# Second stage: expert rows scaled and added four per unit, a tile's sum kept in its bank

### What is the reference?

```python
x = jnp.einsum('nd,nhkd->nhk', q_tok, w_down)      # w_down, w_up: gathered rows
x = jax.nn.gelu(x)
vals = x * jax.nn.softmax(best_s, axis=-1)
out = jnp.einsum('nhk,nhkd->nd', vals, w_up)       # 64 rows of 128 values per token
```

### Which lines change?

Scaling and adding of a group are spread over four units, four rows in each (ScalarE did eight in each of two units, TensorE sixteen in one). The sum of a tile's 64 rows stays in the bank U over its four groups, and VectorE copies it to `up_sum` once, at the start of a unit ("first"), in place of a copy and three additions. The semaphore `group_added`, counted per group by VectorE, becomes `tile_added`, counted per tile.

```diff
-        def walk(b, par, tasks, pieces, own=None):
+        def walk(b, par, tasks, pieces, own=None, first=()):
...
-                    if task == "piece":
-                        for step, shift, f in pieces:
+                    if task in ("piece", "first"):
+                        for step, shift, f in (pieces if task == "piece" else first):
...
-            def add_up(y, _):
+            def add_up(y, i):
                 q, g = divmod(y, GROUPS)
 
                 def f(s, par):
-                    group = GROUPS * (LATE * s + q) + g
-                    wait(pe, group_added, group)
-                    for j in range(GS):
-                        if j % 4 == 0:
-                            pe.wait_ge(up_scaled, GS * group + j + 4)
-                        m = pe.matmul(U[:, 0:P], ident[:, :], rows[:, g * GS + j, P:2 * P],
-                                      start=(j == 0), stop=(j == GS - 1))
-                    m.then_inc(group_upped, 1)
+                    tile = LATE * s + q
+                    if g == 0 and i == 0:
+                        wait(pe, tile_added, tile)
+                    pe.wait_ge(up_scaled, SLOTS * tile + g * GS + 4 * i + 4)
+                    for j in range(g * GS + 4 * i, g * GS + 4 * i + 4):
+                        m = pe.matmul(U[:, 0:P], ident[:, :], rows[:, j, P:2 * P],
+                                      start=(j == 0), stop=(j == SLOTS - 1), skip_group_check=True)
+                    if i == 3:
+                        m.then_inc(group_upped, 1)
                 return f
...
-            late = walk_pieces(add_up, FFN_AT + 8)
+            late = walk_pieces(add_up, FFN_AT + 7, range(4))
...
-                    for j in range(g * GS + 8 * i, g * GS + 8 * i + 8):
+                    for j in range(g * GS + 4 * i, g * GS + 4 * i + 4):
                         row = rows[:, j, P:2 * P]
                         nc.scalar.activation(row, row, ACT.Copy, scale=val[:, j:j + 1]).then_inc(up_scaled, 1)
...
-            late = walk_pieces(gelu, FFN_AT + 5) + walk_pieces(scale_up, FFN_AT + 6, range(2))
+            late = walk_pieces(gelu, FFN_AT + 5) + walk_pieces(scale_up, FFN_AT + 6, range(4))
...
             def norm_a1(s, par):
                 dve.wait_ge(h_loaded, 32 * (s + 1))
-                own.wait()
+                dve.wait_ge(tile_added, LATE * (s + 1))
...
-            def add_group(y, _):
-                q, g = divmod(y, GROUPS)
+            def keep_sum(q):
                 def f(s, par):
-                    dve.wait_ge(group_upped, LATE * GROUPS * s + y + 1)
-                    own.wait()
-                    if g == 0:
-                        own.then(V.tensor_copy(up_sum[:, q, :], U[:, 0:P]))
-                    else:
-                        own.then(V.tensor_tensor(up_sum[:, q, :], up_sum[:, q, :], U[:, 0:P], ALU.add))
-                    dve.sem_inc(group_added, 1)
+                    dve.wait_ge(group_upped, GROUPS * (LATE * s + q + 1))
+                    V.tensor_copy(up_sum[:, q, :], U[:, 0:P]).then_inc(tile_added, 1)
                 return f
 
-            tasks = [("f", False, 0, f_max1), ("a", False, 0, a_m), ("f", False, 0, f_strike1), ("a", True, 4, a_h),
+            tasks = ["first", ("f", False, 0, f_max1), ("a", False, 0, a_m), ("f", False, 0, f_strike1), ("a", True, 4, a_h),
...
-                + walk_pieces(add_group, FFN_AT + 9)
-            rounds(dve, lambda b, par: walk(b, par, tasks, pre_a + pre_f + late, own))
+            sums = [ahead(4 * (GROUPS * q + GROUPS - 1) + FFN_AT + 11, keep_sum(q)) for q in range(LATE)]
+            rounds(dve, lambda b, par: walk(b, par, tasks, pre_a + pre_f + late, own, sums))
```

More of the change, by code:

```diff
@@ L1276, in layer1 @@
         group_upped = sem("group_upped1")
-        group_added = sem("group_added1")
+        tile_added = sem("tile_added1")
         rows_of = hidden.rearrange("n p d -> (n p) d").rearrange("(c p b) d -> b p c d", p=P, b=B)
@@ L1905, in _ @@
             dve.wait_ge(cleared, 3)
-            late = walk_pieces(down, FFN_AT, range(4)) + walk_pieces(gelu_in_, FFN_AT + 4) + walk_pieces(weigh, FFN_AT + 5) \
-                + walk_pieces(add_group, FFN_AT + 9)
-            rounds(dve, lambda b, par: walk(b, par, tasks, pre_a + pre_f + late, own))
+            late = walk_pieces(down, FFN_AT, range(4)) + walk_pieces(gelu_in_, FFN_AT + 4) + walk_pieces(weigh, FFN_AT + 5)
+            sums = [ahead(4 * (GROUPS * q + GROUPS - 1) + FFN_AT + 11, keep_sum(q)) for q in range(LATE)]
+            rounds(dve, lambda b, par: walk(b, par, tasks, pre_a + pre_f + late, own, sums))
 def build(nc, d, out):
```

### What did one profiled run look like?

The page is one execution under the profiler, slowest core; times in us unless marked ns, Lnnn a source line. Parts: engine busy times, 40 slices in busy tenths (PEclk is TensorE's granted clock), DMA queues, the critical chain, the costliest instruction groups (busy, mean ns, idle before and its releaser), DMA issues.

```text
span 8254.9 us, 146597 instructions
## 1 busy us (share of the span) xinstructions
PE 6775.9 (82%) x43408; PEld 4572.8 (55%) x43408; DVE 6342.3 (77%) x27797; ACT 3796.4 (46%) x11186; POOL 4204.0 (51%) x4365
## 2 busy tenths in 40 slices
PE   7888787888878788886248888888888888998999
PEld 3444444444444444444226666666666666666676
DVE  5878787887878787886235888788888888888886
ACT  3444444444444444443224555455555554555452
POOL 1555555555555555556677655555555556555000
PEclk9989999998999899997568888888888888888895
DMA  1222222222222222223333322222222222222000
GB/s 48 82 77 81 79 81 78 80 79 74 80 79 81 78 80 79 75 82 93 105 105 103 90 69 69 70 74 79 74 67 68 71 72 81 72 67 66 4 3 2
DMA packets 255364, 597.82 MB, mean 72 GB/s; under 512 B 73512, under 2 KB 120748, under 8 KB 254384
## 3 DMA queue, kind: packets, MB, share of 16 engines
q0 software_dynamic: 198656, 541.33, 22.5%
q1 hardware_dynamic: 55856, 46.42, 1.8%
HBM read 568.59 MB, written 18.87 MB: 71 GB/s over the span
## 4 chain that ended last, share of the span: by engine, by line
PE 26%; DVE 11%; issue 7%; POOL 4%; ACT 4%; DVEq 0%; DMA 0%; SPq 0%; ACTq 0%; POOLq 0%
PE U L1585 4%; PE SA L1490 4%; PE FO L1558 4%; POOL rows L1418 4%; PE AO L1499 3%; PE FT L1513 2%; ACT rows L1682 2%; PE AT L1513 2%; DVE rows L1854 2%; PE R L1447 2%; DVE f_s L1801 2%; DVE top_b L1808 1%; DVE f_s L1809 1%; PE SF L1546 1%; DVE a_nmax L1790 1%
## 5 line engine op out<-in xcount | busy, mean ns | idle before, releaser
L434 POOL DMA_INDIRECT rows<-experts_dram,fm_of x2048 | 1971.7, 963 | 1102.6 <-issue 606.8
L1418 POOL DMA_INDIRECT rows<-experts_dram,fm x2048 | 1977.4, 966 | 1010.5 <-issue 590.0
L1641 ACT ACTIVATE a_p<-SA,a_nmax 128x512 f32<-128x512 f32 x512 | 352.2, 688 | 1181.7 <-DVE a_nmax L1790 1181.6
L1854 DVE CUSTOM_DVE_ANT_0 rows<-rows,fm 128x128 f32<-128x128 f32 x2048 | 595.4, 346 | 293.6 <-DMA rows<-experts_dram,fm 282.1
L1490 PE MATMUL SA<-k_t_seq,q_t_seq 64*128 64x512 f32 x1024 | 696.3, 766 | 150.0 <-ACT a_p L1641 139.4
L1796 DVE MAX8 top_a<-SF 128x8 f32<-128x512 f32 x512 | 357.5, 698 | 567.2 <-PE SF L1546 516.1
L1499 PEld LDWEIGHTS AO<-v_a_seq,a_pt 128*128 128x128 f32 x4096 | 600.0, 218 | 240.1 <-issue 137.2
L1546 PE MATMUL SF<-k_f_seq,q_f_seq 64*128 64x512 f32 x1024 | 724.8, 795 | 0.6 <-ACT f_e L1657 0.5
L760 ACT ACTIVATE rows<-rows,val 128x128 f32<-128x128 f32 x2048 | 694.6, 402 | 44.7 <-DVE val L1030 44.7
L1585 PE MATMUL U<-rows,ident 128*128 128x128 f32 x4096 | 523.6, 290 | 190.8 <-ACT rows L1682 190.8
L689 ACT ACTIVATE nn<-np 128x128 f32<-128x128 f32 x512 | 158.4, 309 | 1128.6 <-DVE np L906 1128.6
(11 more groups left out here) (243 smaller groups left out, 14302.6 us busy)
## 6 DMA issues: line engine op xcount, KB each, us to landing
rows<-experts_dram,fm_of POOLq DMA_INDIRECT x2048
rows<-experts_dram,fm POOLq DMA_INDIRECT x2048
mid<-rec_of SPq DMA_DIRECT2D x64, 192.0 KB, 2.1
fm_of<-mid SPq DMA_DIRECT2D x32, 192.0 KB
pe_rows<-pe_dram SPq DMA_DIRECT2D x64, 64.0 KB, 1.7
fm<-mid SPq DMA_DIRECT2D x32, 128.0 KB
out<-h_mid_seq SPq DMA_DIRECT2D x64, 64.0 KB
hidden<-fm_of SPq DMA_DIRECT2D x32, 64.0 KB
```

The source lines that it names most:

```text
L434: pool.indirect_dma_start(out=rows[:, j, :], out_offset=None, in_=d["experts"], in_offset=bass.IndirectOffsetOnAxis(ap=idx_of(fm[mp])[:, j ...
L1418: pool.indirect_dma_start(out=rows[:, j, :], out_offset=None, in_=d["experts"], in_offset=bass.IndirectOffsetOnAxis(ap=fm[:, q, P + j:P + ...
L1854: own.mark(V.tensor_tensor_reduce(row, row, fm[:, q, 0:P], 1.0, 0.0, ALU.mult, ALU.add, xd[:, j:j + 1]))
```

### How long did it take before?

| | before |
|---|---|
| median of 3 runs | 8264.01 us (8253.27 to 8264.97) |
| profiled execution: time, span | 8257.04 us, 8254.9 us |
| busy over the span: TensorE (PE), VectorE (DVE) | 82%, 77% |
| ScalarE (ACT), GpSimd (POOL) | 46%, 51% |
| 6000 to 6800 us: PE, DVE, ACT, POOL busy | 711.95, 652.14, 412.06, 423.69 us |
| granted clock of TensorE, 6000 to 6800 us | 0.83 |
| VectorE adding U to up_sum (L1886) | 281 ns each |

### What did the forecast say?

VectorE, waiting for TensorE's scores in the second stage, was taken to bound the kernel; 150 us (additions), 55 us (fewer reads) and 10 us (clock) made 215 us off 8264 us: 8050 us, range 7930 to 8200.

### What happened to the run time?

New time over old: 0.9505, so faster.

| | before | changed |
|---|---|---|
| median of 3 runs | 8264.01 us | 7855.39 us (7842.99 to 7856.94) |
| ratio, 95% interval | | 0.9505 (0.9483 to 0.9526) |
| profiled execution: time, span | 8257.04, 8254.9 us | 7856.94, 7855.1 us |
| 6000 to 6800 us: PE, DVE busy | 711.95, 652.14 us | 732.81, 741.81 us |
| granted clock of TensorE there | 0.83 | 0.93 |

The kernel is 4.95% faster, by 409 us; 8050 us had been forecast, with a range from 7930 us. The first stage is as it was, so all of the gain lies in the second.

What follows compares the result with a forecast made beforehand.

Steps and rivals of the forecast that it cites:

- The bottleneck: Second stage: VectorE has most work per unit and idles 442.8 us in 192 waits for scores between 4400 and 7800 us.
- the fall of the clock behind ScalarE's burst: TensorE, idle 2.16 us behind eight scalings, drops to half clock; bursts of four mean fewer falls, worth only 10 us.
- The sixteen additions: TensorE's sixteen additions every fourth unit make VectorE wait 1.76 us, 225 us for 128 groups; spreading them saves 150 us.
- The fewer reads of U: VectorE's path: of 128 additions into the sum 32 copies remain; 96 fewer, with pauses, save about 55 us.
- Later gathers: Gathers released two units later bring rows late, stalling VectorE 2 us a group: about 8500 us; unlikely, chance of slower 0.07.

### Why was the prediction right in direction and short in size?

**Main cause.** In the kernel before two bursts worked against TensorE: ScalarE's eight scalings left TensorE idle in one unit of each group (2.06 us on average), TensorE then ran most of the next unit at its lower clock (6.77 of 8.30 us), and the unit with the sixteen additions came right after it. Spreading either burst took most of this away: with the additions alone spread the kernel took 7943.96 us, and with the scaling alone spread (its sixteen additions two units later, as the later scalings need) 7941.95 us, where the kernel before took 8250.26 us beside them; some 307 us of the 409 us come with either one. Between 4700 and 6200 us TensorE spent 229 and 239 us at the lower clock in these two, where it spent 466 us before, and the granted clock of that stretch rose from 0.84 to 0.92 in both. That the bursts cost this time is shown. That they did so as a pair, one handing its delay to the other, fits these runs and the order of the units, but is argued.

**The bottleneck: right.** The prediction said that VectorE has the most work and loses its time waiting for the scores. These waits fell from 516.1 to 190.6 us over the span, and between 6000 and 6800 us VectorE is now busy 741.81 us where it was 652.14.

**The step that failed: the fall of the clock behind ScalarE's burst.** The prediction saw the eight products at 1.83 us in place of 1.02 us, called it half the clock, and put 10 us on what shorter scaling bursts would save. That term was mis-sized: the kernel with the scaling alone spread was 308 us faster, though the later place of its additions may have a part in this. The clock was low for 466 of the 1500 us between 4700 and 6200 us, and 95.7 us of VectorE's 202.5 us of waits for scores in that stretch stood right behind the 42 of 195 units whose eight products ran at the lower clock. That the clock costs time, and does not merely go with long units, is shown by adding work: with eight useless products per group behind TensorE's idle time, the kernel before became 92 us faster (ratio 0.9887, 0.9866 to 0.9909) at a granted clock of 0.91 to 0.92. The clock still fell about as often, 40 times against 42, but came back after 6.5 us on average in place of 11.4 us. As these products cost time of their own, 92 us is a lower bound; what the clock alone is worth was not separated from it. The Trainium skill, page "TensorE: Matmul & The Clock Gate", section "HAM oscillation — how this bites in real kernels", describes a loop in which a wait in each pass brings the clock down for the work that follows, in every pass; there the wait is for a DMA. This trace agrees, with another engine's burst as the wait: the clock fell 42 times in a stretch in which 49 groups were added up.

**The sixteen additions: too high by themselves.** They were given 150 us. Put back alone into the changed kernel, two units later in the group than before, they cost 84 us. The prediction put a wait of 1.76 us per group, seen behind them, down to them alone. Their units took 8.79 us before, and 7.37 us in the kernel with the scaling spread and the sum kept in its bank; with the useless products, which bring the clock back before them, they still took 8.77 us. So part of that wait may belong to TensorE's late start or to the place of the additions; which one was not shown. The prediction also summed the bursts as if each had its own price. Put back one at a time into the changed kernel, the scaling by eights cost 56 us (7911.50 us), the sixteen additions 84 us (7939.33 us) and the reading of U after every group 47 us (7902.40 us): 187 us of 409 us; with either burst back alone the clock stayed at 0.91 to 0.93.

**The fewer reads of U: right.** Some 55 us were forecast for 96 additions less on VectorE; read after every group again, the changed kernel took 47 us more. In the kernel with the scaling spread and sixteen additions at once the same part brought nothing that the intervals tell apart (ratio 0.9627 with the reads after every group, 0.9608 with one per tile).

**Later gathers: rightly held unlikely.** The prediction feared that gathers released two units later would stall VectorE. VectorE's waits for gathered rows were 282.1 us and are 294.2 us; GpSimd's waits for the additions went from 398.7 to 339.8 us.

Left open: how the 307 us divide between the idle time, the clock, the burst that follows and, where the scaling alone was spread, the later place of the additions. The kernel with useless products bounds only the clock, from below.

### What carries over to other kernels?

Read a periodic kernel unit by unit, not by averages: here the clock's 0.84 was the mean of stretches at the higher level and of 466 us in 1500 us at the lower, most of them in the same one unit of four. Look for the engine whose burst makes TensorE idle, and put TensorE's movable work into that stretch, or spread the burst; spreading one of the two bursts did most of it here. Prices of parts that cure the same fault cannot be added, so a part's worth has to be measured both alone and by undoing it.

### What was not expected of the hardware?

In the kernel before the granted clock fell 42 times between 4700 and 6200 us, a little less than once per group of some 31 us, and stayed at the lower level for 11.4 us on average. The units whose eight products ran at the lower clock followed units in which TensorE had been idle 2.47 us on average (0.43 us ahead of the other units). An idle time does not settle it alone: behind 2.73 us of idle, in the kernel with the additions alone spread, the eight products still took 1.02 us, and the granted clock was 1.00 from 6008 to 6020 us; after 2.16 us of idle in the kernel before they took 1.83 us. Eight added products behind 2.16 us of idle did not prevent the fall (0.50 from 6010.5 to 6013.5 us), yet the clock was back before the eight products that came next, which took 1.02 us. And work that nobody reads, 8 products in each of 128 groups, made a kernel 1.1% faster.
